# Values multiplied ahead of the next batch's scores in TensorE's attention round

### What is the reference?

```python
def _L1_gnn_ref(h, W, adj):
    qkv = h @ W
    qkv = qkv.reshape(Bn, Nn, 3, H, HEAD_DIM).transpose(2, 0, 3, 1, 4)
    q, k, v = (qkv[0], qkv[1], qkv[2])
    mask = jnp.where(adj == 0, -jnp.inf, 0.0)
    scores = jnp.einsum('bhid,bhjd->bhij', q, k) / np.sqrt(HEAD_DIM) + mask
    attn = jax.nn.softmax(scores, axis=-1)
    out = jnp.einsum('bhij,bhjd->bhid', attn, v)
    return out.transpose(0, 2, 1, 3).reshape(Bn, Nn, OUT_DIM)
x = _layernorm(x + _L0_gnn_ref(x, adj, ...), axis=-1)
x = _layernorm(x + _L1_gnn_ref(x, L1_gnn_W, adj), axis=-1)
```

### What does the change do?

In TensorE's round the call `scores(r + 1, nxt)` is placed behind the product of probabilities and values instead of ahead of it. Instructions, waits, buffers and the other engines' programs are the same.

```diff
                         last.then_inc(s_v, 1)
-                    scores(r + 1, nxt)
                     if here(r - 1):
                         pe.wait_ge(probT_dve, r * 2)
                         pe.wait_ge(probT_act, r * 2)
                         pe.wait_ge(v_made, r)
                         wait(pe, attn_made, r - 1)
                         if here(r + LEAD):
                             pe.wait_ge(s_y, r + LEAD + 1)
                         for kc in range(C):
                             for h in range(HEADS):
                                 rows = slice(h * HD, (h + 1) * HD)
                                 last = pe.matmul(bank[rows, PSUM_O, 0:T], v[:, nxt, kc, rows], probT[:, h, kc, :],
                                                  start=(kc == 0), stop=(kc == C - 1))
                         last.then_inc(s_o, 1)
+                    scores(r + 1, nxt)
```

### What did one profiled run look like?

How to read it: one execution, slowest core, us unless ns; L and a number is a source line. 1 busy time by engine, 2 the same in 40 slices (tenths; PEclk the granted TensorE clock), 3 DMA queues, 4 the chain that set the end, 5 groups by cost and what they waited for, 6 DMA issues and landing times. The chain is left out here.

```text
span 571.2 us, 12634 instructions
## 1 busy us (share of the span) xinstructions
PE 539.4 (94%) x3711; PEld 438.7 (77%) x3711; DVE 448.1 (78%) x1271; ACT 438.6 (77%) x1089; POOL 323.5 (57%) x376
## 2 busy tenths in 40 slices
PE   7799998988999999999999999899999999999983
PEld 6799997655777789888877777777877877777761
DVE  1467775788777877777765788799999999999982
ACT  2477775888666676675856655699999999999992
POOL 2355552466534442423322567658888888888646
PEclk8899999999999999999999999999999999999998
DMA  7900000000000000000000000001111111111101
GB/s 199 290 5 1 1 2 1 1 1 1 0 1 0 1 2 1 1 0 1 0 2 0 1 9 11 29 21 38 48 46 38 37 55 37 37 46 46 49 20 37
DMA packets 18727, 15.91 MB, mean 28 GB/s; under 512 B 1248, under 2 KB 16000, under 8 KB 18688
## 3 DMA queue, kind: packets, MB, share of 16 engines
q1 hardware_dynamic: 18048, 15.14, 9.0%
q10 hardware_dynamic: 640, 0.28, 0.2%
HBM read 7.03 MB, written 4.19 MB: 20 GB/s over the span
## 5 line engine op out<-in xcount | busy, mean ns | idle before, releaser
L1026 ACT ACTIVATE prob<-prob,neg_max 128x256 f32<-128x256 f32 x256 | 140.6, 585 | 0.1
L500 ACT ACTIVATE gate<-bank,bias_half 128x512 f32<-128x512 f32 (+2 forms) x164 | 107.6, 674 | 11.0 <-DVE hid L621 8.3
L386 POOL TENSOR_TENSOR ax_lo<-hid,ax_hi 128x512 fp32r<-128x512 f32 (+2 forms) x32 | 48.1, 1503 | 87.5 <-DVE ax_hi L625 87.5
L666 PE MATMUL bank<-h_hi,w_hi 128*128 128x512 f32 (+2 forms) x230 | 92.6, 402 | 5.3 <-ACT gate L500 4.4
L1077 DVE CUSTOM_DVE_ANT_0 prob<-bank,masked 128x256 f32<-128x256 f32 x256 | 91.5, 414 | 3.3 <-PE bank L1156 3.3
L668 PE MATMUL bank<-h_hi,w_lo 128*128 128x512 f32 (+2 forms) x230 | 90.9, 395 | 0.0
L667 PE MATMUL bank<-h_lo,w_hi 128*128 128x512 f32 (+2 forms) x230 | 90.8, 395 | 0.0
L386 POOL TENSOR_TENSOR h_lo<-hid,h_hi 128x512 fp32r<-128x512 f32 (+2 forms) x34 | 53.9, 1585 | 58.8 <-DVE h_hi L625 58.8
L621 DVE SCALAR_TENSOR_TENSOR hid<-gate,h1b 128x512 f32<-128x512 f32 (+2 forms) x66 | 54.7, 828 | 41.3 <-ACT h1b L507 20.8
L507 ACT ACTIVATE h1b<-cell 128x512 f32<-128x512 f32 (+2 forms) x66 | 39.8, 616 | 60.4 <-DVE cell L611 47.5
L1026 ACT ACTIVATION_READ_ACCUMULATOR prob<-prob,neg_max 128x1 f32 x256 | 71.0, 278 | 0.0
(11 more groups left out here) (131 smaller groups left out, 1303.9 us busy)
## 6 DMA issues: line engine op xcount, KB each, us to landing
adj_nat<-res SPq DMA_DIRECT2D x32, 128.0 KB, 2.0
out_dram<-result SPq DMA_DIRECT2D x32, 128.0 KB, 1.8
res<-in_x_dram SPq DMA_DIRECT2D x1, 512.0 KB, 7.8
adj_nat<-in_adj_dram SPq DMA_DIRECT2D x1, 256.0 KB, 3.2
res<-in_x_dram SPq DMA_DIRECT2D x1, 256.0 KB, 5.6
wqkv<-in_L_gnn_W_dram SPq DMA_DIRECT2D x1, 192.0 KB, 8.6
graph_rows<-in_L_gnn_Wg_dram ACTq DMA_DIRECT2D x2, 64.0 KB, 5.1
graph_rows<-in_L_gnn_bg_dram ACTq DMA_DIRECT2D x2, 64.0 KB, 6.3
```

Source lines behind the costliest of these rows:

```text
L386: pool.tensor_tensor(dst, full, hi.bitcast(F32), ALU.subtract).then_inc(lo_done[slot], 1)
L500: act.activation(gate[:, slot, g, w], bank[:, bank_of(p, seq, slot, g), w], ACT.Tanh, bias=b, scale=1.0 if g == 2 else 0.5).then_inc(gate_ ...
L666: pe.matmul(out_ap, lhs_hi, rhs_hi, start=start, stop=False)
L1026: ins = act.activation(p, p, ACT.Exp, scale=-1.0, bias=neg_max[:, slot, col:col + 1], accum_out=prob_sum[:, slot, col:col + 1])
```

### How fast was the old version?

| | |
|---|---|
| time, median of 3 runs | 572.82 us (572.06 to 572.98) |
| the profiled execution's time | 572.98 us |
| its span | 571.2 us |
| busy share of TensorE (PE) | 94% |
| busy share of VectorE (DVE) | 78% |
| busy share of ScalarE (ACT) | 77% |
| busy share of GpSimd (POOL) | 57% |
| granted TensorE clock, mean | 0.989 of full speed |

### Faster or slower?

New time over old: 1.0596, so slower.

The kernel takes 605.65 us after the change (604.6 to 606.49, 4 runs) against 572.44 us before (571.23 to 572.98, 4 runs): a ratio of 1.0596, with a 95% interval of 1.0573 to 1.062. That is 33.2 us more.

The account below looks back on a forecast made before the run. The prediction took ScalarE's own work to bound the 6.2 us round before, and a three-engine loop of about 7.25 us after; 30 rounds x 1.05 us = 31.5 us gave about 604 us from 572.8, forecast 605 us, range 598 to 612 us.

Parts of the forecast that it names:

- ScalarE's own work bounds the round before: Attention rounds of about 6.2 us: ScalarE's work sets their length, TensorE and VectorE only a tenth or two of a us below.
- the scores had filled just the time in which the product couldn't start: TensorE before the change: scores start at 488.02 us, while ScalarE's copy runs to 489.00; turned order idles about 1 us.
- the delay closes a loop: Three engines per round: ScalarE's copy, product, scores, VectorE to its second maximum, ScalarE's exponentials to the next copy.
- The size of that loop: Per attention round: 1.07 + 1.15 + 0.84 + 4.09 us, together 7.15, with handovers about 7.25 us.
- The four handovers: Between engines in the loop: estimated at 0.05 us each, less some overlap of the two matmul groups.
- ScalarE's part: In the loop, from the start of ScalarE's first exponential to the end of its next last copy: 4.09 us.
- The cost of a round: Rounds 1 to 30, holding both product and scores: about 7.25 us each, 1.05 us more than 6.2.
- The total: Whole kernel: 30 x 1.05 = 31.5 us more, about 604 us from 572.8; forecast 605 us.
- VectorE's loop: VectorE's eight maxima and two copies: nearly as long a loop, so some more time may come, size not given.
- The other side: With ScalarE's copies early enough, product fills TensorE's waits for maxima, some 0.2 us a round: near 567 us; faster: chance 0.02.

### Why was the prediction right?

**The main cause.** The product with the values couldn't start until ScalarE's last copy of transposed probabilities and VectorE's last reading of bank 7 were done, at 502.27 and 502.15 us in one round of the trace after: two locks on it, each of which holds it almost as long as the other. TensorE's work ahead of it had ended at 501.27 us. Before the change the scores of the next batch filled that time; after it, TensorE idles 1.10 us a round, and the scores come behind. Late scores make VectorE's maxima, ScalarE's exponentials and so the next copy late, and a round takes 7.34 us in the mean where it took 6.18 us. Runs showed this: with the product reading untransposed probabilities, which need no copy (the output is then not the attention's), the kernel took 601.58 us; with VectorE reading bank 7 earlier, 606.77 us; with both, 581.25 us; and with bank 7 freed earlier still, 578.66 us and no gap before the product, all in the changed order. Against 605.65 us after the change, each lock opened alone gives back 4 us or nothing, and both give back 24 to 27 of the 33 us. Whether the order itself or those edits cost the remaining 7 us stays open.

TensorE doesn't go round the blocked product to the scores, although their inputs were ready: the last maximum of the batch before was there at 501.48 us, and queries and keys at 500.32 us, yet the scores began at 503.37 us, 1.00 us behind the product. The Trainium skill, in "PSUM — Partial Sum Buffer", section "Engine vs sequencer instructions", states that matmuls start and complete in program order. This trace agrees: the scores, ready 0.89 us before the product started (502.37 us), still started behind it.

**The steps.**

- That ScalarE's own work bounds the round before, with TensorE and VectorE only a tenth or two of a us below it: right for ScalarE, which was busy in all of the 140 us from 400 to 540 us. TensorE was busy for 138.58 us and VectorE for 133.69 us of them, which leaves 0.06 and 0.28 us a round, so VectorE had more room than was said.
- That the scores had filled just the time in which the product couldn't start: right, by the 1.10 us gap.
- That the delay closes a loop from ScalarE's copy through product, scores, VectorE's first two maxima and ScalarE's exponentials back to the copy: right. The waits for copy, scores and maxima recur about once a round in the list of waits, and the parts sum to the 7.38 us of a round.
- The size of that loop, forecast at about 7.25 us: 7.38 us in the 20 rounds inside the kernel's loop, 7.26 us in the unrolled rounds, 7.34 us in the mean of the 29 rounds measured that hold both groups. The four handovers were put at 0.05 us each, less some overlap of the two matmul groups, 0.1 us net. No row stood behind the 0.05 us. In a round of the loop the three that the trace shows took 0.10 us (copy to product), 0.23 us (scores to VectorE) and 0.04 us (maximum to ScalarE), and the overlap of the groups gave back 0.07 us: 0.30 us net. ScalarE's part, put at 4.09 us, was 4.01 us, which cancelled some of that.
- The cost of a round, put at 1.05 us over a round of 6.2 us: the 6.2 us held, with 6.18 us in the mean of the 29 rounds, and the cost was 1.16 us.
- The total: the sum gave 604 us, and the forecast of 605 us added a little for VectorE's loop, which no row priced. That 605.65 us came so near is partly luck. In the two traces the time from the first transposes of y to the end grew by 35.1 us, not 31.5, while the part ahead of them, which the change doesn't touch, was 1.6 us shorter (its end lay between 358.7 and 361.7 us in the six kernels' traces).
- That VectorE has nearly as long a loop: right, and it mattered more than was said. It was named as an addition of unknown size; it is a second lock, which opened only 0.12 us before the first, so that taking the copy away alone gave only 4 us.
- The other side, that the product fills TensorE's short waits for maxima, some 0.2 us a round: it would have needed copies that come 1.1 us earlier, and didn't come about. These waits held TensorE's matmuls for 1.1 us in all between 400 and 560 us of the trace before, 5 times, so there was less to gain than 0.2 us a round. With the product held by neither lock, the changed order still took 578.66 us, above the kernel before.

### What carries over to other kernels?

In an engine that works in its program's order, the place of a group is judged by when its last input comes, not by the work of the engine: a group that has to wait goes behind one that is ready. When a reordered group has several waits, list the end of each, not only the one that the trace names; here the one that the trace didn't name ended 0.12 us before the one it named, and removing the named one alone, which gave 4 us of 33, would have looked like proof that it hardly mattered. To price such a move, follow the delay round the whole cycle of engines, handovers included, and multiply by the rounds.

### What did the runs show of the hardware that was not expected?

The handover from the scores to VectorE took longer inside the kernel's loop than in the unrolled rounds. In the trace after, TensorE's and VectorE's timelines in an unrolled round read:

```profile
400.17 1.15 PE L1156 MATMUL bank<-graph_rows 32*128 32x256 f32 x16
```

```profile
401.38 0.20 DVE L1096 RECIPROCAL inv_sum<-prob_sum 128x8 f32<-128x8 f32 x1 [1.24 <-PE bank L1156]
```

The scores end at 401.32 us by the trace's modelled end, and the reciprocal begins 0.06 us later. In a round inside the loop the same step took 0.23 us (504.52 to 504.75). The step from VectorE's second maximum to ScalarE's exponential went the other way, 0.10 us unrolled (402.22 to 402.32) and 0.04 us in the loop (505.60 to 505.64). The loop's rounds are 7.38 us, this unrolled one 7.27 us. The loop's rounds wait for values that are computed from the loop's counter, and the reciprocal stands behind three such waits; whether that is the reason was not tried.
